# Both halves of an attention step summed in one PSUM bank and turned once, with the instruction orders laid out anew

## The chip, the cores and the metric

The kernel runs on one core of a Trainium2 chip. The metric is the device time of one execution in microseconds (us), the median of several runs. Every duration below is read from one profiled execution.

## What is computed

The reference, cut to what matters (x is 4 x 1024 x 128, 16 heads of 8 channels):

```python
xn = layernorm(x)                                   # over the 128 channels
qkv = einsum('bhce,ef->bhcf', heads(xn), Wqkv) + bqkv
att = einsum('bhqe,bhke->bhqk', q, k) / sqrt(8)
mask = tril(ones((c, c)), k=-1)                     # strictly lower triangle
att = softmax(att * mask)                           # masked scores are 0, not minus infinity
s = einsum('bhqk,bhke->bhqe', att, v).reshape(b, c, d) @ Wr + br
g = silu(fp8_linear(xn))
out = x + s * g
```

Masked entries still take part in the softmax with exp(0 - max), so each query needs its row maximum, the sums over the strict lower triangle, and a suffix sum of v times exp(-max).

## The kernel before

**Steps.** A step is one batch (1024 tokens) and 4 of the 16 heads; there are 16 steps, in 8 pairs (the even and the odd step of a pair have orders of their own). The 1024 queries of a step are two halves of 512; half 1 (the later queries) is done first. Within a step there are two kinds of unit, 39 of each:

- SU, the scores by query (`scores`, L801): TensorE products into one of 3 banks `s_ps`; VectorE takes the row maximum from the bank (`reduce`, L1025), or, for blocks on the diagonal, ScalarE copies them out (`diag`, L649), GpSimd masks them (L1140) and VectorE reduces them (L1034).
- AU, the scores by key (`attend`, L815): TensorE products into one of 3 banks `st_ps`, ScalarE takes the exponential into one of 13 slots `probs` (`exps`, L678), and GpSimd masks the blocks on the diagonal (L1182). The score products of step t+1 are spread among the AU units of step t.

**The maxima as rows.** The maxima of a half (`MAX`, L1044) are split into three bf16 parts by GpSimd (`PARTS`, L1151 to L1161). `fill rows` turns them with four bf16 transposes of 12 columns each into the bank `mix_ps` (L774), `read rows` copies them out (`top_t`, L663), and SyncE stores them as three further rows of the operand `q_op`, so that the products of AU subtract the maximum.

**The sums.** `values` (PV, L834) multiplies the exponentials of a key block with `v_op`, 32 columns for each of 4 heads: the heads write the four groups of 32 partitions of the one bank `pv_ps`. Of the 32 columns 9 are used (8 channels and a count of ones). A step has 12 such products m, 8 of half 1 and 4 of half 0, each with 4 matmuls of the code, which are 8 records in the trace. After m = 7 and after m = 11 comes `SUMS`: ScalarE copies `pv_ps` to `sums_t` (L685), TensorE turns it back with four 128 x 128 float32 transposes into `mix_ps` (`fill out`, L780), and VectorE adds it to what it has (`read out`, function `gather`: L1056 multiplies the old sums by exp(-max), L1061 adds the bank).

**One shared bank.** `mix_ps` also serves all preparation and finishing of pieces of 512 tokens (xt, q, k, v, suf, ffn, ot, y: L729, L735, L743, L763). Each `fill` on TensorE first waits until the `read` of the fill before it is done.

**The order.** Each engine goes through the same list of events and issues its own. The list is a table of positions n, from 0 to 38 within a step (39 and more lie in the next one): `SU_AT`, `PV_AT` (one row for even and one for odd steps), `AT`, `PREPARE`, `FFN` and `FINISH` (n + 39 is the odd step of the pair). At one n stand, in this order: AU n, the SU units, the PV products, then the rest. Products with the same n follow one another without other work in between. `FIRST` and `BETWEEN` order the work ahead of step 0, `LAST_FINISH` and `LEFT_FINISH` that at the end. The slot of AU n in `probs` is that of AU n - 13.

## Time and profile before

| | |
|---|---|
| median of 3 runs | 571.65 us (570.76 to 571.82) |
| profiled execution | 573.34 us, of which the traced span is 571.6 us |
| busy: TensorE, VectorE, ScalarE, GpSimd | 519.5, 467.2, 455.5, 334.3 us |
| mean granted TensorE clock | 0.966 of full speed |

The span runs from the first to the last instruction that the profile holds. An engine's busy time is the union of its instructions. Matmuls overlap: one of 512 columns has a record of 0.38 us, but the next starts 0.22 us after it, so what a matmul costs TensorE is the distance from its start to the start of the next. In the chain of work that ended last, each piece already has that distance as its length.

### The profile page before, as it was taken

To read this page: it belongs to the slowest core of one execution; us is meant where nothing else is said; L and a number is where in the kernel's file an instruction comes from. 1 tells how busy PE (TensorE), PEld (TensorE's weight loads), DVE (VectorE), ACT (ScalarE), POOL (GpSimd) and SP (SyncE) were. 2 spreads that over 40 slices of the span, in tenths; PEclk is the share of its full clock that TensorE was granted. 3 is DMA by queue.
4 is the path that set the end of the run, shared out by engine and by line. 5 is a ranking of instruction groups with operands and counts; after the bars stand their busy time and mean duration, and the time that the engine had idled before them with its cause. 6 is when DMAs were issued, how large, how long until landed. Compare 5 with 4: busy or idle time off the path is not lost.

```text
span 571.6 us, 12883 instructions
## 1 busy us (share of the span) xinstructions
PE 519.5 (91%) x4066; PEld 250.1 (44%) x4066; DVE 467.2 (82%) x862; ACT 455.5 (80%) x950; POOL 334.3 (58%) x688
## 2 busy tenths in 40 slices
PE   2567999997999999999999999999999999999993
PEld 1242435452454435553445435453544444544242
DVE  5798998978887988879987989879897999799323
ACT  1333798788988998889988998889888888898871
POOL 4353486355753686468756685478657465664550
PEclk9866799998999999999999999999999999999998
DMA  5493143030520343031500243032501111010001
GB/s 184 124 272 100 44 164 88 3 85 3 183 69 2 85 157 95 3 103 49 185 21 19 87 167 85 3 103 81 169 5 49 58 43 45 5 60 2 2 19 38
DMA packets 41300, 43.70 MB, mean 76 GB/s; under 512 B 2064, under 2 KB 39440, under 8 KB 41232
## 3 DMA queue, kind: packets, MB, share of 16 engines
q1 hardware_dynamic: 40944, 42.34, 24.5%
q8 instruction: 33, 0.54, 0.4%
q10 hardware_dynamic: 288, 0.53, 0.3%
q14 instruction: 35, 0.29, 0.2%
HBM read 21.50 MB, written 20.97 MB: 74 GB/s over the span
## 4 chain that ended last, share of the span: by engine, by line
PE 73%; DVE 16%; issue 5%; ACT 4%; DMA 1%; POOL 1%; ACTq 0%; POOLq 0%; DVEq 0%; SPq 0%
PE pv_ps L834 21%; PE st_ps L815 20%; PE s_ps L801 19%; DVE tops L1025 6%; PE mix_ps L729 5%; DVE tops L1034 3%; PE mix_ps L780 2%; PE mix_ps L743 2%; DVE scaled L1056 1%; PE mix_ps L774 1%; ACT probs L678 1%; PE st_ps L743 1%; ACT diag L649 1%; DVE stats L886 1%; ACT top_t L663 1%
## 5 line engine op out<-in xcount | busy, mean ns | idle before, releaser
L678 ACT ACTIVATE probs<-st_ps 128x512 f32<-128x512 f32 (+2 forms) x624 | 320.9, 568 | 51.4 <-PE st_ps L815 47.7
L1025 DVE TENSOR_REDUCE tops<-s_ps 128x1 f32<-128x512 f32 (+4 forms) x496 | 292.3, 631 | 49.2 <-PE s_ps L801 47.4
L801 PE MATMUL s_ps<-k_op,q_op 96*128 96x128 bf16 (+3 forms) x1152 | 218.9, 280 | 13.0 <-DVE tops L1025 6.7
L815 PE MATMUL st_ps<-q_op,k_op 128*128 128x512 bf16 (+3 forms) x768 | 218.3, 331 | 5.0 <-ACT probs L678 4.9
L1182 POOL TENSOR_SCALAR_AFFINE_SELECT probs<-probs 128x128 f32<-128x128 f32 (+2 forms) x368 | 128.6, 362 | 120.8 <-ACT probs L678 110.6
L834 PE MATMUL pv_ps<-probs,v_op 128*32 128x512 f32 (+3 forms) x1536 | 150.8, 494 | 0.6 <-POOL probs L1182 0.6
L801 PEld LDWEIGHTS s_ps<-k_op,q_op 96*128 96x128 bf16 x1152 | 96.3, 99 | 79.7 <-DVE tops L1025 33.3
L815 PEld LDWEIGHTS st_ps<-q_op,k_op 128*128 128x128 bf16 x768 | 67.7, 98 | 122.1 <-ACT probs L678 86.6
L649 ACT ACTIVATE diag<-s_ps 128x512 f32<-128x512 f32 x128 | 76.8, 600 | 9.0 <-PE s_ps L801 8.7
L1034 DVE TENSOR_REDUCE tops<-diag 128x8 f32<-128x1024 f32 x64 | 77.6, 1212 | 4.5 <-POOL diag L1140 4.5
L1140 POOL TENSOR_SCALAR_AFFINE_SELECT diag<-diag 128x1024 f32<-128x1024 f32 x64 | 74.4, 1162 | 11.3 <-ACT diag L649 10.0
L834 PEld LDWEIGHTS pv_ps<-probs,v_op 128*32 128x32 f32 x1536 | 36.3, 108 | 54.7 <-ACT probs L678 29.1
L1151 POOL TENSOR_SCALAR top_n<-top 128x16 f32<-128x16 f32 x32 | 12.0, 375 | 56.8 <-issue 43.2
L685 ACT ACTIVATE sums_t<-pv_ps 128x512 f32<-128x512 f32 x32 | 19.4, 605 | 12.6 <-PE pv_ps L834 12.5
L780 PE MATMUL mix_ps<-ident,sums_t 128*128 128x128 f32 x128 | 20.4, 281 | 6.2 <-ACT top_t L663 5.3
L1061 DVE TENSOR_TENSOR num<-scaled,mix_ps 128x144 f32<-128x144 f32 x32 | 9.7, 304 | 13.8 <-PE mix_ps L780 10.8
L780 PEld LDWEIGHTS mix_ps<-ident,sums_t 128*128 128x128 f32 x128 | 14.0, 140 | 13.6 <-ACT top_t L663 10.9
L663 ACT ACTIVATE top_t<-mix_ps 12x512 bf16<-12x512 bf16 x32 | 18.4, 576 | 1.1 <-PE mix_ps L774 0.8
L1056 DVE TENSOR_TENSOR scaled<-num,e 128x144 f32<-128x144 f32 x32 | 15.4, 480 | 0.0
L1102 POOL MEMSET q_op<- 64x2048 f32 x3 | 5.4, 1802 | 16.8 <-DVE probs L945 16.7
L1117 POOL TENSOR_TENSOR qk_p<-qk_f,qk_p 128x512 bf16<-128x512 f32 x12 | 13.8, 1153 | 0.6 <-ACT qk_f L600 0.6
L1129 POOL TENSOR_TENSOR gate<-z,th 128x512 f32<-128x512 f32 x8 | 10.2, 1274 | 6.6 <-DVE th L993 6.6
(111 smaller groups left out, 415.2 us busy)
## 6 DMA issues: line engine op xcount, KB each, us to landing
split_dram<-qk_p SPq DMA_DIRECT2D x36, 384.0 KB, 3.4
q_op<-split_dram SPq DMA_DIRECT2D x32, 288.0 KB
k_op<-split_dram SPq DMA_DIRECT2D x32, 288.0 KB
out<-y SPq DMA_DIRECT2D x8, 256.0 KB, 4.5
split_dram<-qk_p SPq DMA_DIRECT2D x6, 288.0 KB, 4.3
split_dram<-probs SPq DMA_DIRECT2D x6, 288.0 KB, 4.1
x_all<-x SPq DMA_DIRECT2D x3, 512.0 KB, 7.1
split_dram<-qk_p SPq DMA_DIRECT2D x6, 96.0 KB, 2.1
```

The lines of the kernel that those rows point to most:

```text
L649: act.activation(diag[:, k // 2 % 2, k % 2, :, :], s_ps[:, buffer(n, t, SBANKS, NSU), :].rearrange("p (h k) -> p h k", h=G), ACT.Copy)\
L663: act.activation(top_t[:, half, :], mixb_ps[0:NP3 * G, 0:PT], ACT.Copy)\
L678: act.activation(probs[:, buffer(n, t, RING, NAU), 0:w], st_ps[:, buffer(n, t, STBANKS, NAU), 0:w], ACT.Exp, scale=SCALE)\
L729: return lambda to, i: pe.matmul(to, operand[:, P * i:P * (i + 1)], w, start=True, stop=True)
L780: quarters(lambda to, i: pe.transpose(to, sums_t[:, half, P * i:P * (i + 1)], ident[:, :]), "sums_full")
L801: mm = pe.matmul(s_ps[:, buffer(n, t, SBANKS, NSU), c * w:(c + 1) * w], q_op[0:MROW, t % OPS, h, P * i:P * (i + 1)], k_op[0:MROW, t % OPS, ...
L815: mm = pe.matmul(st_ps[:, buffer(n, t, STBANKS, NAU), c * nq:(c + 1) * nq], k_op[:, t % OPS, h, P * kb:P * (kb + 1)], q_op[:, t % OPS, h, ...
L834: mm = pe.matmul(pv_ps[32 * h:32 * (h + 1), q0 - half * PT:q0 - half * PT + nq], v_op[:, par, kb, h, :], probs[:, buffer(n, t, RING, NAU), ...
L1025: dve.tensor_reduce(tops[:, half, i % 4, heads[0]:heads[-1] + 1, slot], s_ps[:, buffer(n, t, SBANKS, NSU), 0:len(heads) * nk * P].rearrang ...
L1034: dve.tensor_reduce(tops[:, half, i:i + 2, :, 2], diag[:, k % 2, :, :, :], AX.X, ALU.max).then_inc(S["diag_reduced"], 1)
L1140: pool.affine_select(out=tile, in_=tile, compare_op=ALU.is_gt, fill=0.0, base=0, pattern=[[0, 2 * G], [-1, P]], channel_multiplier=1)\
L1182: pool.affine_select(out=tile, in_=tile, compare_op=ALU.is_gt, fill=0.0, base=0, pattern=[[0, len(heads)], [1, P]], channel_multiplier=-1)\
```

## The change

Four things change.

- **One bank for both halves.** `v_op` gets 48 columns a head, with the 9 used ones at columns 16 to 24. Half 1 reads columns 0 to 31 (its sums fall on partitions 16 to 24 of a head's 32), half 0 reads columns 16 to 47 (partitions 0 to 8). All 12 products of a step accumulate in `pv_ps`; one copy, one turn of four transposes, one multiplication by exp(-max) over 288 instead of twice 144 elements, and two additions close a step. Only the last step keeps two turns.
- **Rows of the maxima.** `fill rows` becomes four plain matmuls with the identity as the moving operand and a float32 result in place of four transposes.
- **Counts apart.** VectorE's setup `weights` loses its `count` and `num` part, which becomes an event `counts` ahead of the first `mid q`; `measure 2` and `statistics 2` move behind `weights`.
- **Orders.** All tables of positions are new, with `KEY_ORDER`, `DIAG_GAP`, `MASK_DELAY` and `DIAG_DELAY`.

The diff, cut to its core:

```diff
-KEY_ORDER = (3, 6, 4, 5, 0, 2, 7, 1)
-DIAG_GAP = (1, 3)
+KEY_ORDER = (2, 6, 4, 5, 0, 3, 7, 1)
+DIAG_GAP = (2, 3)
-PV_AT = ((9, 14, 17, 17, 22, 27, 30, 30, 36, 37, 40, 40), (7, 16, 18, 18, 25, 30, 30, 30, 35, 40, 40, 40))
+PV_AT = ((9, 12, 17, 17, 24, 27, 30, 31, 36, 40, 40, 42), (10, 14, 16, 19, 24, 31, 32, 32, 38, 38, 41, 41))
-LEFT_FINISH = [('divide', 1), ('times', 1), ('read ot', 1), ('store', 0), ('read y', 0), ('fill y', 0), ('add', 0), ('fill ot', 1), ('read y', 1), ('add', 1), ('fill y', 1), ('store', 1)]
+LEFT_FINISH = [('divide', 1), ('read ot', 1), ('store', 0), ('read y', 0), ('fill y', 0), ('times', 1), ('add', 0), ('store', 1), ('read y', 1), ('add', 1), ('fill ot', 1), ('fill y', 1)]
-PREPARE = {'norm': 1, 'fill xt': 4, 'read xt': 4, 'scan': 12, 'fill q': 12, 'read q': 13, 'mid q': 18, 'low q': 20, 'fill k': 16, 'read k': 16, 'mid k': 21, 'low k': 26, 'split': 24, 'scale': 29, 'fill v': 42, 'read v': 42, 'fill suf': 51, 'read suf': 56}
+PREPARE = {'norm': 1, 'fill xt': 4, 'read xt': 4, 'scan': 12, 'fill q': 12, 'read q': 12, 'mid q': 13, 'low q': 18, 'fill k': 15, 'read k': 17, 'mid k': 18, 'low k': 25, 'split': 28, 'scale': 32, 'fill v': 40, 'read v': 40, 'fill suf': 51, 'read suf': 56}
-AT = ({'max 0': 2, 'fill out 0': 7, 'read out 0': 6, 'fill rows 0': 10, 'read rows 0': 10, 'v': 19, 'fill rows 1': 30, 'read rows 1': 31, 'fill out 1': 33, 'read out 1': 38, 'weight 0': 12, 'weight 1': 29, 'parts 0': 2, 'parts 1': 27, 'load 1': 4, 'load 0': 32}, {'max 0': 4, 'fill out 0': 6, 'read out 0': 6, 'fill rows 0': 10, 'read rows 0': 9, 'v': 18, 'fill rows 1': 31, 'read rows 1': 31, 'fill out 1': 34, 'read out 1': 34, 'weight 0': 4, 'weight 1': 29, 'parts 0': 1, 'parts 1': 27, 'load 1': 3, 'load 0': 31})
+AT = ({'max 0': 2, 'fill out 0': 7, 'read out 0': 7, 'fill rows 0': 10, 'read rows 0': 11, 'v': 25, 'fill rows 1': 31, 'read rows 1': 31, 'fill out 1': 34, 'read out 1': 37, 'weight 0': 16, 'weight 1': 38, 'parts 0': 0, 'parts 1': 27, 'load 1': 0, 'load 0': 35}, {'max 0': 2, 'fill out 0': 5, 'read out 0': 5, 'fill rows 0': 7, 'read rows 0': 7, 'v': 16, 'fill rows 1': 31, 'read rows 1': 31, 'fill out 1': 33, 'read out 1': 34, 'weight 0': 3, 'weight 1': 31, 'parts 0': 0, 'parts 1': 27, 'load 1': 4, 'load 0': 22})
...
+def sums_turn(half, t):
+    return t + 1 + (t == LAST and half == 0)
+def without(what, of, t):
+    return t != LAST and (what == "SUMS" and of[0] == 1 or of[:1] == ["out"] and of[1] == 1)
...
-                        mm = pe.transpose(mixb_ps[0:NP3 * G, P * i:P * (i + 1)], top_p[:, half, i, :, :],
-                                          identb[:, :])
+                        mm = pe.matmul(mix_ps[0:NP3 * G, P * i:P * (i + 1)], top_p[:, half, i, :, :], identb[:, :],
+                                       start=True, stop=True)
...
+                lane = 0 if half else VLANE
...
+                begins = m == 0 or m == NPV1 and t == LAST
+                ends = m + 1 == NPV or m + 1 == NPV1 and t == LAST
...
-                                       v_op[:, par, kb, h, :], probs[:, buffer(n, t, RING, NAU), c * nq:(c + 1) * nq],
-                                       start=(m in (0, NPV1)), stop=(m + 1 in (NPV1, NPV)), skip_group_check=True)
+                                       v_op[:, par, kb, h, lane:lane + 32], probs[:, buffer(n, t, RING, NAU), c * nq:(c + 1) * nq],
+                                       start=begins, stop=ends, skip_group_check=True)
```

## Rows read from the trace of the kernel before

**Rows 1.** The page: busy time of three engines, and the granted clock by slices.

```profile
PE 519.5 (91%) x4066; PEld 250.1 (44%) x4066; DVE 467.2 (82%) x862; ACT 455.5 (80%) x950; POOL 334.3 (58%) x688
...
PEclk9866799998999999999999999999999999999998
```

**Rows 2.** Stretches, us: length, busy time of each engine, clock, DMA share, GB/s.

```profile
108.00:140.00 32.00, 28.58 (x222) 13.70 (x221) 26.62 (x60) 27.48 (x57) 16.11 (x39) 0.95 0.15 39
...
329.80:361.20 31.40, 30.30 (x255) 14.61 (x259) 27.38 (x48) 28.21 (x61) 22.32 (x45) 1.00 0.37 115
361.20:393.30 32.10, 31.89 (x261) 15.95 (x265) 27.97 (x51) 27.89 (x59) 19.81 (x42) 1.00 0.17 47
```

**Rows 3.** Who waited for whom, whole span: us in total, times, longest.

```profile
PEld mix_ps L780 <- ACT top_t L663: 10.9, 15, 1.2
...
PE mix_ps L780 <- ACT top_t L663: 5.3, 8, 0.8
```

**Rows 4.** Timeline of TensorE around the turns of half 1 and half 0.

```profile
341.44 0.33 PE L815 MATMUL st_ps<-q_op,k_op 128*128 128x384 bf16 x1
342.52 0.66 PE L780 MATMUL mix_ps<-ident,sums_t 128*128 128x128 f32 x4 [0.76 <-ACT top_t L663]
...
351.53 0.60 PE L780 MATMUL mix_ps<-ident,sums_t 128*128 128x128 f32 x4
351.96 0.38 PE L815 MATMUL st_ps<-q_op,k_op 128*128 128x512 bf16 x1
```

**Rows 5.** Chain that ended last: start, length, what; around the value products.

```profile
345.93 0.78 PE pv_ps L834 x8
...
347.87 0.79 PE pv_ps L834 x16
348.66 0.32 PE st_ps L815
...
379.81 1.43 PE pv_ps L834 x24
```

**Rows 6.** The same chain around the rows of the maxima.

```profile
387.48 0.32 PE mix_ps L774 x4
387.80 0.27 PE st_ps L815
388.07 0.22 PE s_ps L801
...
388.45 0.23 PE s_ps L801 x4
...
389.60 0.16 PE st_ps L815
```

**Rows 7.** Groups by line: count, busy, mean ns, idle before.

```profile
L685 ACT ACTIVATE sums_t<-pv_ps 128x512 f32<-128x512 f32 x32 | 19.4, 605 | 12.6 <-PE pv_ps L834 12.5
...
L452 DVE TENSOR_TENSOR o_p<-num,rden 128x512 f32<-128x512 f32 x2 | 1.6, 814 | 0.2
```

**Rows 8.** Chain that ended last, in the start of the kernel.

```profile
24.00 1.57 DVE stats L886 x8
...
30.07 1.36 DVE count L914
...
31.60 1.82 DVE num L917
...
40.28 1.20 DVE suf_t L955
```

**Rows 9.** Timeline of the start: lows of piece 0, mid q 1, first scores, first reading.

```profile
17.89 1.29 DVE L945 TENSOR_TENSOR qk_p<-qk_r,qk_p 128x512 bf16<-128x512 f32 x2 [0.53 <-ACT qk_p L605]
...
20.22 0.75 DVE L939 SCALAR_TENSOR_TENSOR qk_r<-st_ps,w_early,probs 128x512 f32<-128x512 f32 x1 [1.04 <-ACT probs L595]
...
27.09 1.25 PE L801 MATMUL s_ps<-k_op,q_op 96*128 96x128 bf16 x6 [5.77 <-DMA k_op<-split_dram]
...
33.45 0.53 DVE L1025 TENSOR_REDUCE tops<-s_ps 128x1 f32<-128x384 f32 x1
```

More of the change, by code:

```diff
@@ L58 @@
 VC = HE + 1
+VLANE = 16
 SCALE = float(1.0 / np.sqrt(np.float32(HE)))
@@ L212 @@
 ORDER = [step_order(0), step_order(1)]
-assert [e[2:] for e in ORDER[1] if e[1] == "FILL"][-1] == ("out", 1)
 PAIRS = STEPS // 2
+LAST = STEPS - 1
 AHEAD = PIECES // B
@@ L250, in events @@
                 its = u + (par + step) // 2
-                if not isinstance(u, int) or 0 <= its < PAIRS:
+                if 0 <= its < PAIRS and not without(what, of, 2 * u + par + step):
                     yield what, its, (par + step) % 2, of
@@ L282, in rest @@
             if at == n:
-                yield "PREPARE", p, None, [stage]
+                yield "SETUP" if stage in ONCE else "PREPARE", p, None, [stage]
     yield from rest(-1)
@@ L662, in rows_copy @@
                     act.wait_ge(S["rows_loaded"], 16 * (2 * t - (1 if half else 0)))
-                act.activation(top_t[:, half, :], mixb_ps[0:NP3 * G, 0:PT], ACT.Copy)\
+                act.activation(top_t[:, half, :], mix_ps[0:NP3 * G, :], ACT.Copy)\
                     .then_inc(S["rows_copied"], 1)
@@ L681, in copy_sums @@
             def copy_sums(half, t):
+                turn = sums_turn(half, t)
                 act.wait_ge(S["pv_done"], NPV * t + (NPV1 if half else NPV))
-                if later(t):
-                    act.wait_ge(S["sums_full"], 2 * t - (1 if half else 0))
-                act.activation(sums_t[:, half, :], pv_ps[:, :], ACT.Copy).then_inc(S["sums_copied"], 1)
+                if turn > 2:
+                    act.wait_ge(S["sums_full"], turn - 2)
+                act.activation(sums_t[:, turn % 2, :], pv_ps[:, :], ACT.Copy).then_inc(S["sums_copied"], 1)
             def finish(stage, p):
@@ L828, in values @@
                     pe.wait_ge(S["v_op_ready"], t + 1)
-                if m in (0, NPV1) and later(t, half):
-                    pe.wait_ge(S["sums_copied"], 2 * t + (0 if half else 1))
+                begins = m == 0 or m == NPV1 and t == LAST
+                ends = m + 1 == NPV or m + 1 == NPV1 and t == LAST
+                if begins and later(t, half):
+                    pe.wait_ge(S["sums_copied"], sums_turn(half, t) - 1)
                 for n in PV_UNITS[m]:
@@ L854, in do @@
                 if what == "AU":
-                    if of[0] == 0 and par == 0 and later(u):
-                        read[0] = (S["num_done"], 4 * u - 1)
                     attend(of[0], u, par)
@@ L1079, in do @@
                     weights()
+                elif what == "SETUP" and of[0] == "counts":
+                    counts()
                 elif what in ("PREPARE", "FFN"):
```

80 lines of the change are left out of this document (38 added, 42 removed).

## The prediction

> **What bounds the kernel now.** The page comes first, for the busy shares. TensorE is busy 519.5 of 571.6 us, VectorE and ScalarE a good 50 us less each [rows 1]. A share is no proof, so the stretches of the steady part come next: in the 63.5 us of one pair of steps (329.8 to 393.3) TensorE is busy 30.30 + 31.89 = 62.19 us and sits without a matmul for only 1.3 us, while ScalarE is idle for 7.4 us and VectorE for 8.2 us [rows 2]. So inside the loop TensorE's own work and its few stalls set the time, and work that is taken from ScalarE or VectorE alone gains nothing there, except where TensorE waits for it. The waits say where that is: the largest one of matmuls in the steady part is the turn of the sums (L780), which waits for ScalarE's reading of the maxima rows out of the shared bank (L663), 8 times for a matmul, 15 times when the weight load ahead of it is counted [rows 3]. Two places lie outside the loop's rule. In the first 36 us VectorE's chain sets the pace [rows 8], and in the second pair the clock dips to 0.95 around a stall [rows 2]; nothing in the diff touches the statistics that stand there, so I leave that alone.
>
> The sum is made against the profiled execution (span 571.6 us, total 573.34 us), and what lies outside the span stays. The median of the runs, 571.65 us, happens to be equal to the span, so a difference in span is taken off the median.
>
> **1. The turns (TensorE).** Before there are 32 turns, after 17 (one a step, two in the last): 15 fewer. An undisturbed turn costs the distance 351.53 to 351.96, 0.43 us [rows 4]. 15 x 0.43 = **-6.5 us**. The product work itself does not change: the same 12 products with the same columns and 32 weight columns, whatever lanes they read.
>
> **2. The wait for the bank.** In the even steps, the turn of half 1 starts 1.08 us after a product that costs 0.16 us [rows 4, 6], so 0.92 us are lost each time. In the order of the code the fill of rows 1 (position 30 or 31) is the fill right before out 1 (33 or 34), and out 0 comes before rows 0, so all 15 waits on top_t in [rows 3] are those of out 1, 8 of them long. That event goes away except in the last step, which is odd. Upper bound: 8 x 0.92 + 7 x 0.14 (the rest of the weight-load waits spread over the odd ones, about (10.9 - 8 x 1.2) / 7 = 0.19, so 0.14 is of that size) = -8.3 us. Lower bound 0: ScalarE is what TensorE waits for there, and TensorE may be stopped a few units later by the exponentials instead. But ScalarE loses a copy of 0.6 us at the same spot [rows 7], so I take the recorded idle time, **-5.3 us** [rows 3].
>
> **3. More groups of value products.** A PV group is a run of products with nothing between. Its column widths are 512 for key blocks up to the diagonal, then 384, 256, 128. A product of 384 columns alone takes 0.78 us, one pair of 256 and 128 takes 0.79, and all three in one group 1.43 [rows 5]: a group costs 0.15 us on its own. The 512-wide product behind it takes 0.32 where 0.22 is the usual [rows 5, 6]: another 0.10. So 0.25 us a group. Distinct positions in PV_AT before: 9 in the even step and 7 in the odd one; after: 10 (9, 12, 17, 24, 27, 30, 31, 36, 40, 42) and 9 (10, 14, 16, 19, 24, 31, 32, 38, 41). That is 3 more in a pair, 24 in all: 24 x 0.25 = **+6.0 us**. The Trainium skill (TensorEngine Tiling (Array Packing), Key Properties) says that changing the tiling mode, not just the tile, drains the engine; value products use 32-column tiles and scores the full array, and the 0.25 us of the rows are what such a change would look like. By that rule too, this part of the change costs time.
>
> **4. The maxima rows.** A fill of rows takes 0.32 us where four products of 128 columns take 0.23, and the 384-wide product behind it takes 0.27 where 0.16 is usual [rows 6]. So 0.2 us of it is not streaming. Two causes are possible. If it is the transpose, the plain product saves it: 32 x 0.2 = -6.4 us. If it is the narrow output (12 columns, a small tile as with the value products, whose surplus of 0.15 and 0.10 is alike), nothing is saved. The 128-wide turn of the sums is a transpose as well and shows no surplus behind it: it takes 0.43, and [rows 4] show the next product right on time. So I take **0**, and keep -6.4 as the other end. What is saved for certain is one switch where rows 1 now stands directly behind a PV group in the odd steps too (position 31; before, 31 against 30): 8 x 0.2 = **-1.5 us**.
>
> **5. ScalarE and VectorE.** ScalarE loses 15 copies of 0.605 us [rows 7], 9 us of idle-engine work; VectorE loses one of four small operations in a step. TensorE does not wait for these except as counted, so **0**. If TensorE's remaining recorded idle time (1.3 us a pair, less the 0.76 of part 2) shrank as well, it would be at most another 8 x 0.5 = -4.
>
> **6. The start.** VectorE's chain holds count (1.36) and num (1.82), 3.2 us, behind the statistics, after 30 us [rows 8]. They move ahead of the first mid q, where VectorE waits for the first product. But low k of piece 0 now stands behind mid q of piece 1, which starts at 20.22 and takes 0.75; before, the two lows of piece 0 were done at 17.89 + 1.29 = 19.18 [rows 9], now low k ends at about 21.6. The first operands are then stored and loaded some 2.4 us later. But the first scores start at 27.09 and VectorE first looks at them at 33.45 [rows 9]: a load that is 2.4 us later still lets them start at 29.5 and end at 30.8, and VectorE is free at 30.1, where count began, plus the scan that is moved ahead of them (one took 1.20) [rows 8]. So the gain is nearly the whole of it: **-3.2 us**. From there until the first step's scores are done VectorE stays the bound, which passes the gain on. Ends: -6 (the bank is also freed earlier for v) and +1 (loads are late after all).
>
> **7. The end.** In LEFT_FINISH `times 1` now stands behind `read y 0`. Before, it filled the time in which VectorE waited for y 0; now its 0.81 us [rows 7] come between that read and the first store, and the very last addition waits for that store. **+0.8 us**, ends 0 and +3 (half 1 of the last step is complete at position 32, before at 30).
>
> **Sum.** -6.5 - 5.3 + 6.0 + 0 - 1.5 + 0 - 3.2 + 0.8 = -9.7 us, so about **562 us**. With the favourable ends (8.3 in part 2, 6.4 in part 4, 6 in part 6, 0 in part 7): -6.5 - 8.3 + 6.0 - 6.4 - 1.5 - 6 = -22.7, 549 us. With the unfavourable ones (0, 0, +1, +3): -6.5 + 6.0 - 1.5 + 1 + 3 = +2.0, 574 us.
>
> **Rivals.** (A) *The rows' surplus is the transpose.* Then 6.4 more go: 555.5 us. For it: the surplus is there [rows 6]. Against it: part 4. It can be seen without doubt in the new trace: fill of rows 0.22 and nothing behind it. Chance 0.12.
>
> (B) *The bank's wait moves.* This one ends on the other side. The even step's `read rows 0` goes from 10 to 11 while `fill q` stays at 12, and in the odd step `fill rows 0` goes from 10 to 7, two positions behind `read out 0` and only five behind `max 0` (six before). With a distance of two positions the old out 1 lost 0.92 us [rows 4]; TensorE runs up to three units ahead of ScalarE, so a distance of one can lose at least that. If it loses 0.92 in every step: 16 x 0.92 = +14.7, which gives 576.7 us. It decides from 9.7 / 16 = 0.6 us a step on. For it: the distances shrink at two places. Against it: ScalarE lost two items just ahead of these places (a copy in each step), and in the even step the one-unit distance stands early in the step, where no wait of `fill q` is among the larger ones. Chance 0.17.
>
> (C) *Gain without use.* TensorE gets its 15 turns back but ScalarE's exponentials stop it again within the step, so that parts 1 and 2 give only the recorded turn time against the groups' price: -6.5 + 6.0 - 1.5 + 0.8 = -1.2, with the start still gaining half: about 569 us. For it: ScalarE is busy 56.1 of 63.5 us [rows 2]. Chance 0.13.
>
> The forecast proper (no rival, 556 to 567 us) has 0.5; the remaining 0.08 is a gain beyond A (orders that also remove the hidden gaps, under 553).
>
> **The numbers.** About 0.2% (1.1 us) is what a measurement of this kernel can tell from no change. Faster by more: 0.5 + 0.12 + 0.08 + most of C (0.10) = 0.80. Within: 0.03 of C and 0.02 of B's milder forms, 0.05. Slower: 0.15. The range runs from 552 (A and most of the gain beyond it) to 572 (C), and leaves out B's 0.15 and about 0.05 below.
>
> **What would show it.** L780 60 fewer matmuls (68 in place of 128), L685 17 in place of 32. No or hardly any wait of L780 on L663. A pair of steps in the steady part about 1 us shorter than 63.5, TensorE still over 95% busy. 19 groups of value products in a pair, each surplus 0.25 us. Fill of rows still 0.32 and 0.27 (if A: 0.23 and 0.16). First AU product about 3 us earlier than before. B would show as waits of L743 or L774 on L663 or L1061. The prediction is wrong if the loop's TensorE is under 95% busy, or if groups of value products next to others cost less than the old rows say.

## The result, and the profile after

The changed kernel takes 566.1 us (median of four runs, 565.7 to 567.3) where the kernel before has 571.7 us beside it: a ratio of 0.9923, interval 0.9896 to 0.9951, which is 4.4 us (the medians differ by 5.6). A second set of runs of it, beside the kernel before again, gave 0.9924 (0.9901 to 0.9947). 9.7 us were forecast: the direction and the range held, the size did not. The profiled execution has a span of 564.2 us against 571.6.

The page after. 55 matmul records of L819 are missing in this trace, so TensorE's share reads one or two per cent low. The second set (e17_changed_again, span 564.9 us) left a trace that holds all 4006 matmuls; TensorE is busy 517.4 us in it, and it is used below where busy or idle time of TensorE is compared.

```profile
PE 508.7 (90%) x3951; PEld 240.3 (43%) x4006; DVE 462.8 (82%) x847; ACT 445.3 (79%) x935; POOL 331.4 (59%) x688
...
PEclk9895999997999999999999999999999999999999
```

A stretch around the clock's dip, and two steady pairs of the complete trace (columns as in [rows 2]).

```profile
103.00:135.00 32.00, 28.35 (x217) 13.12 (x217) 25.43 (x58) 26.19 (x53) 14.31 (x36) 0.89 0.07 20
...
264.58:328.01 63.43, 61.84 (x501) 29.50 (x500) 54.71 (x96) 54.55 (x118) 41.09 (x87) 1.00 0.26 81
328.01:390.54 62.53, 61.75 (x501) 29.47 (x500) 53.83 (x96) 54.56 (x118) 41.33 (x87) 1.00 0.27 82
```

To see where the time went, take one event as a milestone: the third value product of the even step, the first one at position 17 in both kernels. Timeline of TensorE, first the kernel before (pairs 1 and 8), then the changed one.

```profile
74.14 0.64 PE L834 MATMUL pv_ps<-probs,v_op 128*32 128x512 f32 x4
...
514.42 0.64 PE L834 MATMUL pv_ps<-probs,v_op 128*32 128x512 f32 x4
```

```profile
70.14 0.64 PE L841 MATMUL pv_ps<-probs,v_op 128*32 128x512 f32 x4
...
509.42 0.64 PE L841 MATMUL pv_ps<-probs,v_op 128*32 128x512 f32 x4
```

| stretch | before | after | difference |
|---|---|---|---|
| start to the first milestone | 74.1 | 70.1 | -4.0 |
| seven pairs, 1 to 8 | 440.3 | 439.3 | -1.0 |
| from the eighth to the end | 57.2 | 54.8 | -2.4 |

The seven pairs, one by one, from the same milestones:

| pair | 1 | 2 | 3 | 4 | 5 | 6 | 7 |
|---|---|---|---|---|---|---|---|
| before | 67.2 | 61.7 | 62.9 | 63.8 | 63.5 | 61.5 | 59.7 |
| changed | 67.7 | 62.6 | 63.4 | 63.4 | 62.5 | 60.8 | 58.9 |

The seven pairs were to give some 6 us, and gave 1.0 between these two traces. The fifth pair, the one that the prediction looked at, is 0.9 us shorter, as forecast; the second and third, at full clock, are 0.8 and 0.6 us longer. The first depends on how long the clock dips, see the last section.

Two traces can't carry the split by stretches, though. Nine kernels of this study with the start of before reach the first milestone after 71.5 to 74.1 us (mean 72.8), nine with the new start after 70.1 to 73.3 (mean 71.5): 1.2 us apart, not 4.0. Three more traces whose loop differs from the changed kernel's in nothing or only in the rows' transposes have 437.7 to 437.9 us for the seven pairs, and a second trace of the loop of before (e9_counts_only) has 442.3, with a second and third pair of 62.3 and 63.5. So the loop's gain lies between 1.0 and 4.6 us, about 3 in the middle.

The waits, groups, timeline and chain of the changed kernel, against [rows 3], [rows 4], [rows 6] and [rows 7].

```profile
PE mix_ps L739 <- DVE xn L936: 11.8, 7, 9.6
...
PE mix_ps L784 <- ACT sums_t L689: 3.1, 9, 0.8
```

```profile
L784 PE MATMUL mix_ps<-ident,sums_t 128*128 128x128 f32 x68 | 10.5, 277 | 3.1 <-ACT sums_t L689 3.1
...
L689 ACT ACTIVATE sums_t<-pv_ps 128x512 f32<-128x512 f32 x17 | 10.5, 617 | 1.8 <-PE pv_ps L841 1.8
```

```profile
348.37 0.63 PE L784 MATMUL mix_ps<-ident,sums_t 128*128 128x128 f32 x4 [0.19 <-ACT sums_t L689]
...
378.98 0.63 PE L739 MATMUL mix_ps<-ident,xn 128*128 128x128 f32 x4 [0.43 <-DVE xn L936]
```

```profile
64.03 0.32 PE mix_ps L778 x4
64.35 0.27 PE st_ps L819
```

68 turn matmuls in place of 128 and no wait of a turn on the maxima rows: both are as the change says. The remaining turn waits 0.19 us in the steady part, where the turn of half 1 waited 0.76; over the whole kernel the turns now wait 3.1 us for ScalarE's copy of the sums, where the turns of before waited 6.2 for the rows and the sums. But a new stop of some 0.4 us stands at the turn of the norm (L739; its 9.6 us at the start stood there before too, so 2.2 of the 11.8 are new), and the maxima rows still take 0.32 us with 0.27 behind them, though they are plain products now.

### The profile page after: what moved, and what is told of

It is laid out like the page before. It is cut to its first block, busy times and chain, and to the rows that moved or that the text cites. A ratio compares the mean times of both kernels' runs of the same rounds, so it can differ in the third digit from the quotient of the medians.

```text
span 564.2 us, 12618 instructions
## 1 busy us (share of the span) xinstructions
PE 508.7 (90%) x3951; PEld 240.3 (43%) x4006; DVE 462.8 (82%) x847; ACT 445.3 (79%) x935; POOL 331.4 (59%) x688
## 4 chain that ended last, share of the span: by engine, by line
PE 62%; DVE 17%; issue 8%; ACT 7%; POOL 5%; DMA 1%; ACTq 0%; DVEq 0%; another core or an unknown queue 0%; POOLq 0%
PE pv_ps L841 19%; PE s_ps L805 16%; PE st_ps L819 16%; DVE tops L1031 7%; PE mix_ps L733 5%; ACT probs L681 4%; DVE tops L1040 3%; PE mix_ps L747 1%; POOL diag L1152 1%; DVE xn L936 1%; PE mix_ps L778 1%; DVE scaled L1064 1%; POOL probs L1194 1%; PE mix_ps L784 1%; ACT sums_t L689 1%
## 5 line engine op out<-in xcount | busy, mean ns | idle before, releaser
L819 PE MATMUL st_ps<-q_op,k_op 128*128 128x512 bf16 (+3 forms) x713 | 201.9, 326 | 3.8 <-issue 1.5
L841 PE MATMUL pv_ps<-probs,v_op 128*32 128x512 f32 (+3 forms) x1536 | 156.4, 499 | 0.4 <-ACT probs L681 0.4
L819 PEld LDWEIGHTS st_ps<-q_op,k_op 128*128 128x128 bf16 x768 | 67.8, 98 | 123.6 <-ACT probs L681 82.9
L652 ACT ACTIVATE diag<-s_ps 128x512 f32<-128x512 f32 x128 | 79.4, 620 | 9.4 <-PE s_ps L805 9.4
L1152 POOL TENSOR_SCALAR_AFFINE_SELECT diag<-diag 128x1024 f32<-128x1024 f32 x64 | 70.3, 1099 | 5.5 <-ACT diag L652 5.1
L1163 POOL TENSOR_SCALAR top_n<-top 128x16 f32<-128x16 f32 x32 | 11.6, 364 | 51.1 <-issue 39.1
L666 ACT ACTIVATE top_t<-mix_ps 12x512 bf16<-12x512 f32 x32 | 18.4, 574 | 2.9 <-PE mix_ps L778 2.9
L1071 DVE TENSOR_TENSOR num<-scaled,mix_ps 128x144 f32<-128x144 f32 x32 | 8.5, 301 | 10.1 <-PE mix_ps L784 8.6
L739 PE MATMUL mix_ps<-ident,xn 128*128 128x128 f32 x28 | 4.9, 301 | 11.8 <-DVE xn L936 11.8
L1137 POOL TENSOR_TENSOR qk_p<-qk_r,qk_p 128x512 bf16<-128x512 f32 x12 | 13.9, 1158 | 0.9
L778 PEld LDWEIGHTS mix_ps<-identb,top_p 128*12 128x12 bf16 x128 | 8.0, 89 | 14.3 <-issue 10.0
L778 PE MATMUL mix_ps<-identb,top_p 128*12 128x128 bf16 x128 | 12.8, 224 | 1.4 <-POOL top_p L1173 1.0
L1132 POOL TENSOR_TENSOR qk_r<-qk_f,qk_p 128x512 f32<-128x512 f32 x12 | 14.0, 1163 | 0.0
```

The source lines that it names most:

```text
L652: act.activation(diag[:, k // 2 % 2, k % 2, :, :], s_ps[:, buffer(n, t, SBANKS, NSU), :].rearrange("p (h k) -> p h k", h=G), ACT.Copy)\
L666: act.activation(top_t[:, half, :], mix_ps[0:NP3 * G, :], ACT.Copy)\
L778: mm = pe.matmul(mix_ps[0:NP3 * G, P * i:P * (i + 1)], top_p[:, half, i, :, :], identb[:, :], start=True, stop=True)
L819: mm = pe.matmul(st_ps[:, buffer(n, t, STBANKS, NAU), c * nq:(c + 1) * nq], k_op[:, t % OPS, h, P * kb:P * (kb + 1)], q_op[:, t % OPS, h, ...
L841: mm = pe.matmul(pv_ps[32 * h:32 * (h + 1), q0 - half * PT:q0 - half * PT + nq], v_op[:, par, kb, h, lane:lane + 32], probs[:, buffer(n, t ...
L1152: pool.affine_select(out=tile, in_=tile, compare_op=ALU.is_gt, fill=0.0, base=0, pattern=[[0, 2 * G], [-1, P]], channel_multiplier=1)\
```

## Experiments

Every ratio is to the kernel before on the same chip; 0.1% is 0.57 us. "Tables" are the written orders: positions of the value products (PV_AT), score tables (SU_AT, KEY_ORDER, DIAG_GAP and the delays of masks and diagonal blocks), step table (AT), preparation tables (PREPARE, FFN, FINISH).

**The two halves of the change apart.** One kernel has the single turn with every order of before (and the transposes for the rows); the other has every new order with two turns.

```diff
 # e1_turn_only: the changed kernel, with
-KEY_ORDER = (2, 6, 4, 5, 0, 3, 7, 1)
+KEY_ORDER = (3, 6, 4, 5, 0, 2, 7, 1)
-PV_AT, SU_AT, ..., PREPARE, FFN, FINISH, AT, FIRST, BETWEEN of after
+PV_AT, SU_AT, ..., PREPARE, FFN, FINISH, AT, FIRST, BETWEEN of before
 # e2_orders_only: the kernel before, with every order of after (start and end too), the counts apart, and
-                        mm = pe.transpose(mixb_ps[...], top_p[:, half, i, :, :], identb[:, :])
+                        mm = pe.matmul(mix_ps[...], top_p[:, half, i, :, :], identb[:, :], start=True, stop=True)
```

> The kernel before, with the one-bank sums and the single turn of a step alone; every order, the transposes of the maxima rows and the start are those of before. Theory 1 (the turn gains what was forecast and the new orders take it back): 15 turns of 0.43 us and nearly all of the 8.3 us of waiting for the bank go, while the groups of value products stay 16 in a pair: about 12 to 14 us faster than before, 558 to 560 us. Theory 2 (the time of the turn cannot be used, since ScalarE's exponentials stop TensorE again a few units later): 1 to 4 us faster, 568 to 571 us, with the freed time showing as longer distances in front of the scores by key.

> The kernel before, with two turns a step as before, but all the new orders, the start of the changed kernel and the plain products for the maxima rows. Theory 1: the orders cost 24 more groups of value products (0.25 us each, 6 us) and new stalls of 1 to 1.5 us a pair, less 4 us at the start and 2 at the end: about 5 to 10 us slower than before, 577 to 582 us. Theory 2: the orders are neutral in the loop, and the start and the end show: 3 to 6 us faster, 566 to 569 us.

Measured: single turn alone 0.9951 (0.9929 to 0.9972), 2.8 us; orders alone 1.0034 (1.0016 to 1.0051), 1.9 us slower. The orders came out between their two theories. The single turn is worth 6.3 us among the new orders (1.0034 to 0.9923) and 2.8 among the old. Parts 1 and 2 had 11.8 for it. For the orders (parts 3, 4, 6 and 7) the prediction had +6.0 - 1.5 - 3.2 + 0.8 = +2.1 us, and they cost 1.9. So the miss of the sum, 5.3 us, lies in the turn (5.5), as far as runs with intervals of 1.0 to 1.6 us to each side can say. A steady pair of the kernel with the orders alone, two turns in each step:

```profile
264.91:328.91 64.00, 62.77 (x509) 30.34 (x508) 54.81 (x98) 55.25 (x120) 41.77 (x87) 1.00 0.26 80
```

TensorE is busy 62.2 us a pair before [rows 2], 62.8 with the orders alone, and 61.8 with the single turn too (above): 0.9 us for two turns, where part 1 had 2 x 0.43. Its idle time in a pair is what did not follow: 1.3 us before [rows 2] (1.7 in the fourth pair), 1.2 with the orders alone, and 1.6 and 0.8 in the fourth and fifth pair of the changed kernel, where part 2 wanted some 0.65.

Where the rest went among the old orders is in the groups of TensorE, first of before, then of the single turn (busy and mean, then idle time and what ended it):

```profile
L801 PE MATMUL s_ps<-k_op,q_op 96*128 96x128 bf16 (+3 forms) x1152 | 218.9, 280 | 13.0 <-DVE tops L1025 6.7 <-DMA k_op<-split_dram 5.8
L815 PE MATMUL st_ps<-q_op,k_op 128*128 128x512 bf16 (+3 forms) x768 | 218.3, 331 | 5.0 <-ACT probs L678 4.9
L780 PE MATMUL mix_ps<-ident,sums_t 128*128 128x128 f32 x128 | 20.4, 281 | 6.2 <-ACT top_t L663 5.3 <-ACT sums_t L685 0.8
```

```profile
L816 PE MATMUL s_ps<-k_op,q_op 96*128 96x128 bf16 (+3 forms) x1152 | 219.2, 280 | 17.3 <-DVE tops L1042 9.9 <-DMA k_op<-split_dram 6.8 <-POOL probs L1205 0.4
L830 PE MATMUL st_ps<-q_op,k_op 128*128 128x512 bf16 (+3 forms) x768 | 218.8, 332 | 10.1 <-ACT probs L692 8.9
L795 PE MATMUL mix_ps<-ident,sums_t 128*128 128x128 f32 x68 | 10.5, 277 | 0.9 <-ACT sums_t L700 0.8
```

The 5.3 us of waiting at the bank are gone (6.2 to 0.9), but waits for the exponentials grow from 4.9 to 8.9 and those for the maxima from 6.7 to 9.9: 7.2 us more. TensorE arrives earlier at the next place where it needs ScalarE or VectorE. That is rival C's mechanism, among the old orders. In the changed kernel it looks different: the complete trace has only 0.7 us of waits for exponentials, but 9.1 for the maxima (6.7 before), 3.1 at the turns and 2.2 new ones at the norm.

**Is it ScalarE's load at that place?** The scale was moved out of the way.

```diff
 # e10_turn_scale_late: the single turn alone, and
-PREPARE = {... 'scale': 29, ...}
+PREPARE = {... 'scale': 50, ...}
```

> The single turn under the old orders (the kernel of e1) with one ScalarE instruction of 0.73 us (scale, the copy of a piece for the second branch) moved from position 29 to position 50, out of the stretch in which TensorE was seen to stop for the exponentials (0.67 us in each even step, at the place where it waited for the bank before). Theory 2 (ScalarE's queue sets the time in that stretch, so the turn's time can only be had if ScalarE is relieved there): the stop of 0.67 shrinks to under 0.2 and e1 gets 3 to 5 us faster over its six pairs, 565 to 567 us. Theory 1b (the time goes to many small stops, this one is not special): under 1 us, 568.5 to 570 us.

Measured: 0.9955 (0.9940 to 0.9971), the same. So it is not this one instruction. The timeline of that kernel shows two engines that starve each other in turn:

```profile
211.17 1.28 PE L852 MATMUL pv_ps<-probs,v_op 128*32 128x128 f32 x16
...
212.27 0.39 PE L789 MATMUL mix_ps<-identb,top_p 128*12 128x128 bf16 x4
...
212.96 0.49 ACT L692 ACTIVATE probs<-st_ps 128x384 f32<-128x384 f32 x1 [0.52 <-PE st_ps L830]
...
214.34 0.39 PE L830 MATMUL st_ps<-q_op,k_op 128*128 128x256 bf16 x2 [0.50 <-ACT probs L692]
```

While TensorE works through value products and rows it makes no new scores for ScalarE, which runs dry for 0.52 us; 1.4 us later TensorE waits 0.50 for ScalarE.

**Rows by transpose or by product; the groups of value products.**

```diff
 # e3_transposes: the changed kernel, with
-                        mm = pe.matmul(mix_ps[...], top_p[:, half, i, :, :], identb[:, :], start=True, stop=True)
+                        mm = pe.transpose(mixb_ps[...], top_p[:, half, i, :, :], identb[:, :])
 # e4_old_groups: the changed kernel, with
-PV_AT = ((9, 12, 17, 17, 24, 27, 30, 31, 36, 40, 40, 42), (10, 14, 16, 19, 24, 31, 32, 32, 38, 38, 41, 41))
+PV_AT = ((9, 14, 17, 17, 22, 27, 30, 30, 36, 37, 40, 40), (7, 16, 18, 18, 25, 30, 30, 30, 35, 40, 40, 40))
```

> The changed kernel with the four bf16 transposes for the maxima rows in place of the plain products. If the surplus of 0.2 us of such a fill is that of the narrow output: no difference, 566 us, and distances of 0.32 for the fill and 0.27 behind it, as before and after. If plain products save something that is hidden by another wait: up to 2 us slower.

> The changed kernel with the old positions of the value products alone (16 groups in a pair in place of 19). Theory 1: 24 groups fewer at 0.25 us give 6 us, 560 us. Theory 2 (a group's price is paid where TensorE would have waited anyway, or the old positions free the slots of the exponentials too late): within 2 us of the changed kernel, 564 to 568 us.

Measured on one chip: with transposes 0.9899 (0.9874 to 0.9923), with the old positions 0.9991 (0.9975 to 1.0007). The transposes cost nothing that these runs can tell. The old positions cost 3.9 us against the changed kernel's 0.9923, and 5.3 against its twin with transposes on the same chip. Part 3 wanted them to save 6.0, and neither theory of the expectation had a loss of more than 2. In this kernel a part of rival B stands as it was named: the fill of q and k (L747) waits for the reading of the maxima rows (L666), five times, 2.2 us.

From this I took a third theory: that shorter runs of value products keep ScalarE fed and so are worth more than their price. It says that the new positions gain by themselves.

```diff
 # e12_turn_new_groups: the single turn alone; e13_before_new_groups: the kernel before; each with
-PV_AT of before
+PV_AT of after
```

> The single turn with all old orders, and of the new tables only the positions of the value products. It has three more groups in a pair than the single turn alone (569.5 us). If a group's price is its 0.25 us and nothing else counts (the prediction's part 3), it costs 24 x 0.25 = 6.0 us: 575.5 us. If shorter uninterrupted runs of value products keep ScalarE fed and give back more than their price (the changed kernel with the old positions was 6.6 us slower), it is near 565 us. If the new positions only fit together with the new places of ScalarE's and VectorE's other work, it stays within 2 us of 569.5 us or is slower.

> The kernel before with only the new positions of the value products: two turns a step, old orders. If a group costs only its 0.25 us: 571.7 + 6.0 = 577.7 us. If the shorter runs are the gain on their own, 566 to 569 us. If they need the single turn (half 1 of a step must be complete before its own turn, which stands at position 33 or 34, and the new positions end it at 32 instead of 30, right before the turn), slower than 573 us.

(By the ratios, the "6.6 us" in this expectation is 3.9 to 5.3; 6.6 is the difference of the two spans.) Measured: 1.0221 (1.0197 to 1.0245) and 1.0418 (1.0393 to 1.0442). The third theory falls. Alone, the new positions cost 15.4 us beside the single turn and 24 us in the kernel before, far above their price. They pay only with the rest. Which rest? The timeline of the single turn with new positions shows one stop of the kind:

```profile
360.94 1.09 POOL L1163 TENSOR_SCALAR_AFFINE_SELECT diag<-diag 128x1024 f32<-128x1024 f32 x1
361.11 1.24 DVE L1075 TENSOR_TENSOR scaled<-num,e 128x288 f32<-128x288 f32 x1
...
362.45 0.52 DVE L1082 TENSOR_TENSOR num<-scaled,mix_ps 128x144 f32<-128x144 f32 x2
...
362.88 0.69 DVE L1042 TENSOR_REDUCE tops<-s_ps 128x2 f32<-128x512 f32 x1
...
363.72 0.38 PE L816 MATMUL s_ps<-k_op,q_op 96*128 96x512 bf16 x1 [0.98 <-DVE tops L1042]
```

VectorE works off its own block (scaling, two additions) just when TensorE needs a maximum read: TensorE waits 0.98 us.

```diff
 # each: e12_turn_new_groups with these taken from after
 # e15_score_tables:   KEY_ORDER, DIAG_GAP, SU_AT, MASK_DELAY, DIAG_DELAY
 # e16_work_tables:    AT, PREPARE, FFN, FINISH
 # e19_at_only:        AT
 # e20_prepare_only:   PREPARE, FFN, FINISH
```

> Single turn with the new positions of the value products (585.5 us on a chip where the kernel before had 573.3) plus the new places of the score units, the new key order and the new delays of masks and diagonal blocks; fills, reads and VectorE's and ScalarE's other work stay where they were. If the new positions cost 15 us there because VectorE's maxima were late for a score unit (the stop of 1.16 us at 362.40 and of 0.78 at 385.54 in that run) and because groups stand alone, these tables mend it: under 572 us. If the fills and reads are what doesn't fit, it stays above 580 us. Equal shares: about 577 us.

> The complement: the same kernel plus the new places of fills, reads and the other work (the tables of one step, preparation, filter and finish), with the old places of the score units, old key order and delays. If the score units are what doesn't fit, it stays above 580 us; if the fills and reads are, under 572 us; equal shares: about 577 us.

> Single turn with the new positions of the value products (1.0221 of the kernel before) plus the table of one step alone: new places of the fills and reads of out and rows, of v, of the weights and parts of VectorE, and of the loads. All of the work tables together brought it to 1.0048. The trace of the kernel without them has TensorE stopped for 0.98 us at 363.72 by a maximum that VectorE starts late, because it has just worked off the scaling (1.24 us) and two additions of the sums (0.52 us): weight 1 at position 29. If that is the main stop, this table alone brings most of it: under 1.010. If not, it stays above 1.017.

> The complement: plus the preparation, filter and finish tables alone. If the stops of that kernel come mostly from the scaling and the sums, it stays above 1.015; if they come from the other work (norm, filter, divide, y), under 1.010.

The start, the end and the transposes of the rows are those of before in all rows but the last two.

| single turn with | ratio | interval |
|---|---|---|
| old tables throughout | 0.9951 | 0.9929 to 0.9972 |
| new positions of value products | 1.0221 | 1.0197 to 1.0245 |
| and the score tables | 1.0131 | 1.0095 to 1.0166 |
| and the preparation tables | 1.0126 | 1.0100 to 1.0151 |
| and the step table | 1.0019 | 1.0003 to 1.0036 |
| and the step and preparation tables | 1.0048 | 1.0025 to 1.0071 |
| everything new (the changed kernel) | 0.9923 | 0.9896 to 0.9951 |
| everything new but the positions | 0.9991 | 0.9975 to 1.0007 |

The step table (fills, reads, weights, loads of one step) mends 11.5 of the 15.4 us, each of the others about 5, and the gains don't add. By the expectations: score tables and preparation tables came out between their two bounds, the step table alone under its 1.010, as if the named stop were the main one, and the step and preparation tables together (574.7 us) between 572 and the 577 of equal shares. A steady pair takes 63.2 us in the single turn alone and 65.5 with the new positions. Of the 2.3 us, 0.5 are matmul time of TensorE, which is the groups' price, and 1.8 are stops: it is without a matmul for 1.7 us in the one and for 3.5 in the other, and for 1.7 again with the step table. With the step table the same scaling takes 664 ns instead of 1237. Summaries of its line, single turn with new positions, with the step table too, and with the score tables too (shortest, median, longest):

```profile
L1075 DVE TENSOR_TENSOR scaled<-num,e x17: 299/1237/1350, 96.7 to 569.4; 128x288 f32<-128x288 f32 x15, 128x144 f32<-128x144 f32 x2
```

```profile
L1075 DVE TENSOR_TENSOR scaled<-num,e x17: 296/664/836, 95.4 to 556.6; 128x288 f32<-128x288 f32 x15, 128x144 f32<-128x144 f32 x2
```

```profile
L1075 DVE TENSOR_TENSOR scaled<-num,e x17: 298/447/535, 96.0 to 565.6; 128x288 f32<-128x288 f32 x15, 128x144 f32<-128x144 f32 x2
```

The third row also says that this one operation is not the whole cause: it is shortest in a kernel that is still at 1.0131 (its profiled execution had a granted clock of only 0.95 throughout the loop; four of its other five had 0.966 to 0.967 over the whole execution and stay at 579 us). What is shown is that most of the loss is time in which TensorE waits for the others, and that moving the others' work takes it away again; I have no single wait that carries the 15 us.

**The new stop at the norm's turn.**

```diff
 # e14_xt_later: the changed kernel, with
-PREPARE = {'norm': 1, 'fill xt': 4, 'read xt': 4, ...}
+PREPARE = {'norm': 1, 'fill xt': 6, 'read xt': 6, ...}
```

> The changed kernel with the fill and the read of xt moved from position 4 to 6. TensorE waits there seven times for VectorE's xn, 11.8 us of recorded waits, of which up to 0.6 us a pair is a matmul's wait. If that wait is a loss of its own, up to 4 us go (562 us). If TensorE's freed time only comes back at the next wait for ScalarE or VectorE, it stays within 1 us of 566.1 us.

Measured: 0.9962 (0.9947 to 0.9977), 2.2 us slower than the changed kernel by the ratios, whose intervals hardly overlap; the pairs agree, the fifth has 63.6 us in place of 62.5. The steady waits on xn are gone, only the first is left; the turn of the sums, the next fill of the same bank, now waits for the reading of xt:

```profile
PE mix_ps L739 <- DVE xn L936: 9.2, 1, 9.2
...
PE mix_ps L784 <- ACT xn_t L590: 6.1, 5, 3.7
```

11.8 - 9.6 = 2.2 us of steady waits left one fill. Of the 6.1 at the next, 3.7 are one wait at 129 us, at the stop of the statistics, where the changed kernel waits 2.4 for a maximum; the other four are 2.4 us. So the wait moved to the next fill of the bank and grew a little, which is rival B's mechanism with another trigger than the one I named.

**The start and the statistics.** The counts alone moved forward; and two attempts to take apart the last statistics, which stand right before the clock's dip.

```diff
 # e9_counts_only: the kernel before, with
-                ... ("SETUP", "statistics", 1), ("PREPARE", "norm", 1), ("PREPARE", "fill xt", 0) ...
+                ... ("SETUP", "statistics", 1), ("PREPARE", "norm", 1), ("SETUP", "counts", 0), ("PREPARE", "fill xt", 0) ...
 # e5_stats_late: the changed kernel, with
-BETWEEN = {('measure', 2): -1, ('statistics', 2): -1, ...}
+BETWEEN = {('measure', 2): 20, ('statistics', 2): 20, ...}
 # e6_split_stats: the changed kernel, with
-STATISTICS = (1, 0, 6)
+STATISTICS = {(1, 0, 6): "moments", (1, 0, 16): "root", (1, 0, 24): "inverse"}
```

> The kernel before with the count part of the setup alone moved ahead of the first q. By the length of count and num in the old trace (1.36 and 1.82 us) on the chain: 3.2 us faster, 568.5 us; the two take 0.2 and 0.4 us at the new place, as in the changed kernel. If the start has slack elsewhere (operands loaded late): 0 to 1 us.

> The changed kernel with the statistics of blocks 8 to 15 moved behind score unit 20 of the first step, when GpSimd's fills of q_op and k_op are over. Theory P (VectorE's tensor_scalar, cast and copy wait for GpSimd's fills: in the trace each of them ends when a fill ends): the two instructions of 1.48 and 1.60 us take 0.17 each, and 2.8 us go off the start, 563 us. Theory Q (they are slow for another reason, such as small shapes): they keep their length and only change place, 566 us.

> The changed kernel with the statistics of the last 16 blocks, in the second pair, split in three events (VectorE's moments at position 6, ScalarE's square root at 16, VectorE's reciprocal at 24), so that ScalarE does not wait for VectorE in front of the exponentials. If the halved clock of 6.8 us that follows the stop of about 2 us there is caused by it: both go, 3 to 5 us faster, 561 to 563 us, with a granted clock of 1.00 from 58 us to the end of the loop. If the clock falls all the same: at most 1 to 2 us.

Measured: counts alone 0.9965 (0.9948 to 0.9981), 2.0 us; statistics late 0.9947 (0.9927 to 0.9967), 1.4 us slower than the changed kernel by the ratios, with intervals that overlap, and not the 2.8 us faster of theory P; statistics in parts 0.9914 (0.9890 to 0.9937), the same as the changed kernel. Late statistics are short (below) but ScalarE's square root then waits up to 6.7 us for them, with the diagonal copies behind it. In parts, the stop only splits, from about 125 us to 126 and 141 us, with a clock dip at each place. What the split leaves in is on ScalarE: around this one square root it loads a table and then loads one back for the exponentials, in the changed kernel

```profile
123.17 1.28 ACT L581 ACT_TABLE_LOAD   x1
...
125.06 1.28 ACT L681 ACT_TABLE_LOAD   x1
```

and in parts at 135.79 and 137.32, 1.28 us each, right before TensorE waits up to 1.03 us for exponentials at 139 to 142 us. ScalarE's wait for VectorE was 0.38 us there. VectorE's share of the stop is another one: busy with the statistics, it kept TensorE waiting 2.4 us for a maximum, and still 1.7 in parts. Doing the square root without a table load of its own has not been tried.

**The end.**

```diff
 # e8_old_end, e18_old_end_again: the changed kernel, with
-LEFT_FINISH = [('divide', 1), ('read ot', 1), ('store', 0), ('read y', 0), ('fill y', 0), ('times', 1), ('add', 0), ...]
+LEFT_FINISH = [('divide', 1), ('times', 1), ('read ot', 1), ('store', 0), ('read y', 0), ('fill y', 0), ('add', 0), ...]
 # e17_changed_again: the changed kernel, unedited
```

> The changed kernel with the old order of the end (the list of what is left after the last step). The prediction's part 7 says that the new order costs 0.8 us: then this one is 0.8 us faster, 565.3 us. The trace of the changed kernel, in which the last addition waits for no store, says that the new order gains 1 to 1.4 us: then this one is slower, 567.1 to 567.5 us.

> The changed kernel itself, on the chip of the next run, so that the two can be held against each other. 0.9923 of the kernel before.

> The changed kernel with the old order of the end, beside the changed kernel. The first run of it gave 0.9874 of the kernel before, where the changed kernel had 0.9923. If the new order costs 0.8 us (the prediction's part 7) the ratio to the changed kernel is 0.9985; by the first run it would be 0.995, 2.8 us; if the new order gains what the trace of the changed kernel seemed to say, 1.002.

Measured: 0.9874 (0.9847 to 0.9900); then, on one chip, changed kernel 0.9924 (0.9901 to 0.9947), old end 0.9893 (0.9867 to 0.9918). Both times the old end is ahead, by 2.8 and 1.8 us. The intervals overlap, so the ratios alone don't show it, but the timelines, in which no chance of the start enters, have the same sign. From the last addition of the sums to the end, changed kernel first, then the old end:

```profile
554.72 0.30 DVE L1071 TENSOR_TENSOR num<-scaled,mix_ps 128x144 f32<-128x144 f32 x1 [4.34 <-PE mix_ps L784]
...
557.71 0.63 PE L767 MATMUL mix_ps<-ident,o_p 128*128 128x128 f32 x4 [1.47 <-DVE o_p L455]
...
561.73 0.69 DVE L469 TENSOR_TENSOR y<-y,x_all 128x512 f32<-128x512 f32 x1
```

```profile
555.74 0.30 DVE L1071 TENSOR_TENSOR num<-scaled,mix_ps 128x144 f32<-128x144 f32 x1 [4.34 <-PE mix_ps L784]
...
558.08 0.66 PE L767 MATMUL mix_ps<-ident,o_p 128*128 128x128 f32 x4 [0.83 <-DVE y L1015]
...
562.13 0.69 DVE L469 TENSOR_TENSOR y<-y,x_all 128x512 f32<-128x512 f32 x1
```

From start to start 7.01 us with the new order, 6.39 with the old: the new order costs 0.6 us. The turn of the last output (L767) shows where: 2.99 us after the addition with the new order, where it waits for the product o_p that `times 1` makes, and 2.34 with the old. The changed kernel with the old end has the lowest medians of this study (565.6 and 565.8 us).

## Why the prediction was right or wrong

**What bounds the kernel**: right for the steady part. TensorE is busy 61.8 of 63.4 and 62.5 us. What I did not draw from it is that a TensorE without stops of its own takes back little: the other two engines are close behind at every unit.

**Part 1, the turns (-6.5)**: right as TensorE's own time, 60 matmuls fewer and 0.9 us less busy in a pair. As span it is right only among the new orders, where parts 1 and 2 together gave 6.3 us; among the old ones they gave 2.8.

**Part 2, the wait for the bank (-5.3)**: the step that failed. The wait is gone as said; the time is not. I took "the recorded idle time" as gain, with 0 only as a bound, and the bound is what came: 6.3 us for both parts is part 1 alone. Among the old orders the runs show 7.2 us of new waits for exponentials and maxima in its place. Among the new ones it is not the exponentials (0.7 us, 4.9 before): it is the maxima, the remaining turns and the norm's turn, and TensorE idles 1.6 and 0.8 us a pair, not 0.65.

**Part 3, more groups of value products (+6.0)**: right as TensorE's own time, and no price of the positions. TensorE's busy time on value products is 150.8 us before and 156.4 after, 5.6 more, and one group that stands alone still shows its price, a full product in the group 0.99 and 0.32 behind it. But "24 x 0.25" prices a position by its own switch alone. What a position does to the exponentials, the maxima and the fills beside it is larger than that and can have either sign: +24, +15.4 and about -4 to -5 us for the same twelve and twelve positions in three surroundings. That the orders as a whole came out at +1.9 where the sum had +2.1 is therefore at least partly luck: its terms are not separated by these runs, and one of them, the start, is smaller than forecast. (The three rows give 0.14 us for a group on its own, not 0.15, which moves nothing.) Chain rows of the changed kernel, steady pair:

```profile
357.05 0.99 PE pv_ps L841 x8
358.05 0.32 PE st_ps L819
```

The Trainium skill (TensorEngine Tiling (Array Packing), Key Properties) has the drain at a change of tiling mode; these rows agree, with 0.32 us behind the group where 0.22 is usual. The rule held and was no guide to the sum.

**Part 4, the maxima rows (0)**: right. 0.32 and 0.27 with plain products too, and no difference with the transposes put back. Rival A is out. That the narrow output is the cause is what is left of the two that I named; no run varies the width. The gain of 1.5 us for adjacency (8 x 0.2 is 1.6) can't be told apart from the rest of the step table.

**Part 5, ScalarE and VectorE (0)**: right in that 15 fewer copies on ScalarE and 15 fewer scalings on VectorE, engines with idle time, brought nothing that shows by itself; wrong in its silence on where their work stands. In the kernel with the single turn and the new positions a delayed block on VectorE is what stops TensorE at 363.72.

**Part 6, the start (-3.2)**: right in mechanism, somewhat too large for its own edit. The counts alone gave 2.0 us (1.1 to 3.0 by the interval). The 4.0 us between the two profiles are no measure of it: over nine traces each the first milestone comes 1.2 us earlier. Timeline of VectorE after:

```profile
12.80 0.17 DVE L922 CAST count<-count_i 128x8 f32<-128x8 int32 x1
13.00 0.42 DVE L925 COPY num<-count 128x128 f32<-128x128 f32 x2
```

They vanish rather than move: 0.6 us in place of 3.2.

**Part 7, the end (+0.8)**: right in sign and nearly in size, 0.6 us, but by another path, so the size is partly luck. The last addition waits for no store. `times 1` comes later, with it the turn of the last output, its products and the additions behind them. My own later reading, that without a wait for a store the new order gains, was wrong as well. The stretch from the eighth milestone to the end is 2.4 us shorter all the same. In the kernel with the single turn and all old orders it has 55.5 us, where before has 57.2 and the changed kernel 54.8, so most of it seems to come with the single turn; the granted clock there, 0.96 before and 0.99 after, has a share that I have not split off.

**The rivals**: what came is between the forecast proper and C. C named the kind of mechanism, a wait that comes back at another engine, and gave 569 us; its own wait, for the exponentials, is that of the single turn among the old orders and not of the changed kernel. B's wait is small here: in the changed kernel five weight loads of L747 wait 2.1 us in all for L666 and seven of L778 2.1 us for L1071, at most 0.6 each. It grows to waits of matmuls with the old positions and with the later xt.

## What to carry to other kernels

With one engine nearly full and two behind it at 85%, time taken out of the first was worth about a quarter of itself here under the old orders and half under the new ones: count a removed wait as moved until the next wait has been priced. Do not price a position in a hand-written order by its own cost: a table of positions has a value only together with the tables beside it, and a change of one alone cost more than five times here what the whole brings. Look at which small operations stand under a long operation of a neighbouring engine; their length there, not their length alone, is what the chain sees.

## What the runs showed of the hardware

In the start of the changed kernel two small operations of VectorE end when a running GpSimd operation ends (VectorE, then GpSimd):

```profile
25.07 1.48 DVE L902 TENSOR_SCALAR mean<-mean 128x8 f32<-128x8 f32 x1
...
26.82 1.60 DVE L909 TENSOR_SCALAR vareps<-var 128x8 f32<-128x8 f32 x1
```

```profile
24.73 1.80 POOL L1115 MEMSET k_op<- 64x2048 f32 x1
26.59 1.80 POOL L1117 MEMSET k_op<- 3x2048 f32 x1
```

25.07 + 1.48 = 26.55 and 24.73 + 1.80 = 26.53; 26.82 + 1.60 = 28.42 and 26.59 + 1.80 = 28.39. The same two operations, placed where GpSimd is quiet (the kernel with late statistics), take a tenth:

```profile
51.09 0.17 DVE L902 TENSOR_SCALAR mean<-mean 128x8 f32<-128x8 f32 x1
...
51.56 0.17 DVE L909 TENSOR_SCALAR vareps<-var 128x8 f32<-128x8 f32 x1
```

The counts went from 1.44 to 0.17 and from 1.96 to 0.42 in the same way, and the scaling above runs from 0.44 to 1.35 us. With the new positions alone eleven of its fifteen operations of 288 elements take 1.23 us or more, and each of these starts 0.05 to 0.17 us behind a select of GpSimd (L1163, 1.09 us) that reads diagonal blocks. The Trainium skill (SBUF — State Buffer, Terms) describes it: VectorE and GpSimd share a port pair that one of them holds for a whole instruction, and "the loser fully blocks". The trace agrees.

The clock in the second pair of steps fell once more, after TensorE had stood for 2.4 us until 125.94 and for 0.7 until 127.01. Chain of the changed kernel: a piece of 1.22 us that the chain calls issue is the time of ScalarE's table load at 125.06 (1.28 us), behind the square root and ahead of the next exponential. Eight value products after it take 1.87 us, where eight of that width take 0.99 at full clock.

```profile
125.14 1.22 issue
...
128.05 1.87 PE pv_ps L841 x8
```

The granted clock is 1.00 from 118 to 126 us and 0.57 from 126 to 134: most of that stretch was at the lower of its two levels, 1.2 GHz. The stretch of 32 us around it has 0.89, where before a like one had 0.95 [rows 2]. How long the dip lasts differs from execution to execution, though: the stretch from the first to the second milestone takes 67.7 and 67.6 us in the two traces of the changed kernel (granted clock 0.95 over it), and 66.2 to 66.4 in three traces of kernels that differ from it only in the end or the rows' transposes (0.97). Before had 67.2 at 0.97. So the 0.5 us that it came out longer are the execution's, not the change's.
